# Query and key parts written at every stacked place, one reading transfer per half, and all attention transfers issued by Sync

### Which function is being tuned?

```python
q = jnp.einsum('oc,bct->bot', Wq, target) + bq[None, :, None]
k = jnp.einsum('oc,bcs->bos', Wk, source) + bk[None, :, None]
v = jnp.einsum('oc,bcs->bos', Wv, source) + bv[None, :, None]
# reshaped to (b, HEADS, HEAD_DIM, t)
dot = jnp.einsum('bhdt,bhds->bhts', q, k) / math.sqrt(HEAD_DIM)
mask = target_mask[:, :, :, None] * source_mask[:, :, None, :]
dot = mask * dot - (1.0 - mask) * NEG
amap = jax.nn.softmax(dot, axis=-1) * mask
out = jnp.einsum('bhts,bhds->bhdt', amap, v)
...
x = x + xattn(layernorm(x), ctx, mask, mask, Wq, bq, Wk, bk, Wv, bv)
x = x + ffn(layernorm(x), gate_w, w1, w2)      # top 2 of 8 experts, silu(g) * u
```

### Which lines change?

The projection weights and biases are permuted on the host so that the channels of a unit come by dimension first, then by head. Device memory now holds the stacked layout itself (`stack_d`): each part is stored at all of its six places, with a repeated source, in three transfers for q and three for k, twice the bytes of before. One transfer for each half then reads the q and k stacks of four heads, and one more the mask rows, where there were eight. Every transfer that ACT issued in the attention moves to Sync, at set places between Sync's own.

```diff
-        split_d = dram("split_d", [2, 2, 3, D, UH, T], BF16)
-        mrow_d = dram("mrow_d", [2, B, T], BF16)
+        stack_d = dram("stack_d", [2, 2, len(PAIRS), D, UH, T], BF16)
+        mrow_d = dram("mrow_d", [B, 2, 4, T], BF16)
...
-        qs = [sb(f"qs{i}", [P, UH, T], BF16) for i in range(2)]
-        ks = [sb(f"ks{i}", [P, UH, T], BF16) for i in range(2)]
+        qk = [sb(f"qk{i}", [P, 2, UH, T], BF16) for i in range(2)]
+        qs, ks = ([t[:, side] for t in qk] for side in range(2))
...
-                for side, buf in ((0, qs[half(w)]), (1, ks[half(w)])):
-                    for first, n, part in RUNS:
-                        if side == 0:
-                            src = split_d[half(w), 0, part:part + 1, :, heads, :].broadcast_to([n, D, 4, T])
-                        else:
-                            src = split_d[half(w), 1, 0:n, :, heads, :]
-                        sp.dma_start(buf[D * first:D * (first + n), heads, :],
-                                     src.rearrange("i d h t -> i d (h t)")).then_inc(stacked[g].sem, 16)
-                    sp.dma_start(buf[BIAS_ROW:BIAS_ROW + 1, heads, :],
-                                 mrow_d[side:side + 1, batch(w):batch(w) + 1, :].broadcast_to([1, 4, T])
-                                 ).then_inc(stacked[g].sem, 16)
+                sp.dma_start(qk[half(w)][0:BIAS_ROW, :, heads, :],
+                             stack_d[half(w), :, :, :, heads, :].rearrange("s i d h t -> (i d) s h t")
+                             ).then_inc(stacked[g].sem, 16)
+                sp.dma_start(qk[half(w)][BIAS_ROW:BIAS_ROW + 1, :, heads, :],
+                             mrow_d[batch(w):batch(w) + 1]).then_inc(stacked[g].sem, 16)
+
+            def keep_split(w, side):
+                sp.wait_ge(split.sem, split.at(w - 2, (side, 3)))
+                for first, n, part in RUNS:
+                    if side == 0:
+                        src = parts[:, 0, part:part + 1, :].broadcast_to([P, n, T])
+                    else:
+                        src = parts[:, 1, 0:n, :]
+                    sp.dma_start(stack_d[half(w), side, first:first + n].rearrange("i d h t -> (d h) i t"), src
+                                 ).then_inc(split_kept.sem, 16)
...
# Sync, unit(u); store_product, load_product, store_x1, store_recip and load_recip
# are ACT's functions of before with act replaced by sp
                     stack(u + 1, 1)
+                if has(u - 1):
+                    store_product(u - 1, 1)
...
+                if has(u - 1):
+                    load_product(u)
+                if has(u - 2):
+                    store_x1(u)
                 if has(u + 2):
...
-                    for side in range(2):
-                        sp.wait_ge(split.sem, split.at(u, (side, 3)))
-                        for i in range(3):
-                            sp.dma_start(split_d[half(w), side, i].rearrange("d h t -> h d t"),
-                                         parts[:, side, i, :]).then_inc(split_kept.sem, 16)
+                    keep_split(w, 0)
+                if has(u - 1):
+                    store_recip(u)
+                if has(u + 2):
+                    keep_split(u + 2, 1)
+                if has(u):
+                    store_product(u, 0)
+                if has(u - 1):
+                    load_recip(u)
+                if has(u + 2):
                     sp.wait_ge(split_kept.sem, split_kept.at(u, "split"))
-                    stack(w, 0)
+                    stack(u + 2, 0)
...
# ACT, unit(u)
-                    if s == 0 and has(u - 2):
-                        store_x1(u)
-                    if s == 1 and has(u - 1):
-                        load_product(u)
...
-                    if s == 4 and has(u - 1):
-                        store_recip(u)
-                    if s == 6 and has(u - 1):
-                        load_recip(u)
...
# host
+    def by_dim(a):
+
+        return a.reshape(-1, 2, UH, D).transpose(0, 1, 3, 2).reshape(-1, C)
+
```

More of the change, by code:

```diff
@@ L159, in build @@
         attention(nc, load_expert, x, ctxt, mask, maskc, maskd, wq, wk, wv, bq, bk, bv, gate, ident, ut, iotas,
-                  out, split_d, mrow_d, pv_d, recip_d, routed_d, idf, counts, io, tab, ends, pairi, pad)
+                  out, stack_d, mrow_d, pv_d, recip_d, routed_d, idf, counts, io, tab, ends, pairi, pad)
         experts(nc, load_expert, wring, weights_in, out, routed_d, idf, tab, ends, pairi)
 def attention(nc, load_expert, x, ctxt, mask, maskc, maskd, wq, wk, wv, bq, bk, bv, gate, ident, ut, iotas,
-              out, split_d, mrow_d, pv_d, recip_d, routed_d, idf, counts, io, tab, ends, pairi, pad):
+              out, stack_d, mrow_d, pv_d, recip_d, routed_d, idf, counts, io, tab, ends, pairi, pad):
     st = ExitStack()
@@ L266, in attention @@
         split_kept = Count(sem("split_kept"), of(2, "split"), 6 * 16)
-        stacked = [Count(sem(f"stacked{g}"), of(2 - g, "g"), 16 * (2 * len(RUNS) + 2)) for g in range(2)]
+        stacked = [Count(sem(f"stacked{g}"), of(2 - g, "g"), 32) for g in range(2)]
         vmade = Count(sem("vmade"), of(0, "v"))
@@ new lines, in store_product, with store_x1 @@
+            def store_product(u, g):
+                sp.wait_ge(pv_out.sem, pv_out.at(u, g))
+                if (due := den_in.at(u - 1, "d")) is not None:
+                    sp.wait_ge(den_in.sem, due)
+                if (due := post_in.at(u - 1, "p")) is not None:
+                    sp.wait_ge(post_in.sem, due)
+                sp.dma_start(pv_d[half(u), g].rearrange("h r t -> (h r) t"), ov[:, g, :]
+                             ).then_inc(pv_kept[g].sem, 16)
+            def store_x1(u):
+                v = u - 2
+                sp.wait_ge(post.sem, post.at(u - 1, "x1"))
+                sp.dma_start(out[rows(v), :], x1[:, half(v), :]).then_inc(x1_kept.sem, 16)
@@ new lines, in load_product @@
+            def load_product(u):
+                v = u - 1
+                product = pv_d[half(v)].rearrange("g h r t -> (g h) r t")
+                for g in range(2):
+                    sp.wait_ge(pv_kept[g].sem, pv_kept[g].at(v, "g"))
+                if (due := rec_made.at(u - 1, "r")) is not None:
+                    sp.wait_ge(rec_made.sem, due)
+                sp.dma_start(den[:, :], product[:, D, :].rearrange("h (j t) -> h j t", t=32)
+                              ).then_inc(den_in.sem, 16)
+                if (due := post.at(u - 1, "x1")) is not None:
+                    sp.wait_ge(post.sem, due)
+                sp.dma_start(num[:, :], product[:, 0:D, :]).then_inc(post_in.sem, 16)
+                sp.dma_start(xr[:, :], x[rows(v), :]).then_inc(post_in.sem, 16)
@@ new lines, in store_recip, with load_recip @@
+            def store_recip(u):
+                sp.wait_ge(rec_made.sem, rec_made.at(u, "m"))
+                sp.dma_start(recip_d[half(u - 1)].rearrange("h (j t) -> (h j) t", t=32), rec[:, 1, :]
+                              ).then_inc(rec_kept.sem, 16)
+            def load_recip(u):
+                sp.wait_ge(rec_kept.sem, rec_kept.at(u, "k"))
+                if (due := post.at(u - 1, "mul")) is not None:
+                    sp.wait_ge(post.sem, due)
+                sp.dma_start(rb[:, :], recip_d[half(u - 1)].rearrange("h (o t) -> h o t", o=1)
+                              .broadcast_to([UH, D, T])).then_inc(rb_in.sem, 16)
@@ L387, in _ @@
             sp.wait_ge(ones_made, 4)
-            sp.dma_start(mrow_d.rearrange("w b t -> b w t"), mrow[:, :, :]).then_inc(mrow_kept, 16)
-            sp.wait_ge(mrow_kept, 16)
+            for side in range(2):
+                sp.dma_start(mrow_d[:, side], mrow[:, side:side + 1, :].broadcast_to([B, 4, T])
+                             ).then_inc(mrow_kept, 16)
+            sp.wait_ge(mrow_kept, 32)
             for i in range(4):
@@ L395, in _ @@
                 unit(u)
+            for g in range(2):
+                sp.wait_ge(pv_kept[g].sem, pv_kept[g].total())
+            sp.wait_ge(x1_kept.sem, x1_kept.total())
             sp.wait_ge(plan, 2)
@@ L518, in product_out @@
                 nc.scalar.activation(ov[:, g, :], pvb[:, :], ACT.Copy).then_inc(pv_out.sem, 1)
[L519 to L560, removed]
             def transposed_out(u):
@@ L608, in _ @@
                 unit(u)
-            for g in range(2):
-                act.wait_ge(pv_kept[g].sem, pv_kept[g].total())
-            act.wait_ge(x1_kept.sem, x1_kept.total())
         @block.vector
@@ L1356 @@
         "maskd": np.tile(f32("mask_Bx1x2048_fk1").reshape(B, D, 32).transpose(1, 0, 2), (UH, 1, 1)),
-        "wq": f32("L0_xattn_Wq").T, "wk": f32("L0_xattn_Wk").T, "wv": f32("L0_xattn_Wv").T,
+        "wq": by_dim(f32("L0_xattn_Wq").T), "wk": by_dim(f32("L0_xattn_Wk").T), "wv": f32("L0_xattn_Wv").T,
         "maskc": f32("mask_Bx1x2048_fk1").reshape(B, 4, P).transpose(2, 0, 1),
-        "bq": f32("L0_xattn_bq").reshape(2, P).T, "bk": f32("L0_xattn_bk").reshape(2, P).T, "bv": f32("L0_xattn_bv"),
```

(2 more changed lines are left out.)

### What did one profiled run look like?

One profiled execution on the slowest core, in us unless ns is written; L12 is line 12 of the kernel. 1 busy time (PEld: TensorE's weight loads), 2 busy tenths in 40 slices (PEclk: granted clock), 3 DMA queues, 4 the chain that ended last, 5 costly groups with the idle time before them and its releaser, 6 DMA issues. The chain is left out here.

```text
span 1047.7 us, 13045 instructions
## 1 busy us (share of the span) xinstructions
PE 847.7 (81%) x3720; PEld 371.2 (35%) x3721; DVE 546.1 (52%) x1133; ACT 312.8 (30%) x615; POOL 368.3 (35%) x380
## 2 busy tenths in 40 slices
PE   2077978988988788789888888515999999999995
PEld 0022323322332232233233222213555555555552
DVE  3084767767777578667767875241232323322222
ACT  0003554544455345355445556400000000000000
POOL 6244225535634635734733622230111111111111
PEclk9567998998999899999999999856999999999998
DMA  6422553654654645654453442232353544544332
GB/s 170 118 65 65 151 161 117 177 149 129 195 153 123 183 112 161 186 141 106 143 151 101 123 131 78 89 114 66 61 137 66 143 104 99 143 107 96 60 60 40
DMA packets 73257, 125.08 MB, mean 119 GB/s; under 512 B 15712, under 2 KB 29552, under 8 KB 73208
## 3 DMA queue, kind: packets, MB, share of 16 engines
q1 hardware_dynamic: 39432, 69.65, 24.7%
q10 hardware_dynamic: 26032, 36.98, 11.7%
q0 software_dynamic: 7744, 17.86, 8.9%
HBM read 77.34 MB, written 46.72 MB: 118 GB/s over the span
## 5 line engine op out<-in xcount | busy, mean ns | idle before, releaser
L697 DVE TENSOR_REDUCE mx<-tile 128x2 f32<-128x1024 f32 x256 | 306.6, 1216 | 125.6 <-PE tile L975 121.7
L585 ACT ACTIVATE pr<-sc 128x512 f32<-128x512 f32 x512 | 267.7, 603 | 271.7 <-PE sc L962 271.2
L975 PE MATMUL tile<-ks,qs 97*128 97x512 bf16 x512 | 164.2, 414 | 38.3 <-DMA ks<-mrow_d 28.1
L962 PE MATMUL sc<-qs,ks 100*128 100x512 bf16 x512 | 164.2, 402 | 36.8 <-DMA qs<-mxt 27.7
L1265 POOL DMA_INDIRECT out_dram<-y,ids x36 | 56.1, 1558 | 283.9 <-DVE ids L1190 279.8
L991 PE MATMUL pvb<-pr,vp 128*32 128x512 f32 x1024 | 142.0, 628 | 0.0
L485 POOL TENSOR_TENSOR att<-num,rb 128x512 f32<-128x512 f32 x16 | 20.2, 1265 | 270.0 <-DMA rb<-recip_d 270.0
L1315 PE MATMUL dp<-wring,at 128*128 (+1 forms) x216 | 102.2, 609 | 13.4 <-DVE at L1200 13.4
L1245 ACT ACTIVATE sg<-gp 128x352 f32<-128x352 f32 x36 | 16.7, 463 | 292.0 <-PE up L1294 292.0
L975 PEld LDWEIGHTS tile<-ks,qs 97*128 97x128 bf16 x512 | 41.8, 102 | 171.6 <-DVE mx L697 71.5
L962 PEld LDWEIGHTS sc<-qs,ks 100*128 100x128 bf16 x512 | 49.2, 103 | 141.5 <-ACT pr L585 64.7
(11 more groups left out here) (117 smaller groups left out, 731.0 us busy)
## 6 DMA issues: line engine op xcount, KB each, us to landing
split_d<-parts SPq DMA_DIRECT2D x96, 128.0 KB
wring<-w_dram SPq DMA_DIRECT2D x32, 352.0 KB, 5.1
xl<-routed_d ACTq DMA_DIRECT2D x38, 257.0 KB, 2.7
pv_d<-ov ACTq DMA_DIRECT2D x32, 256.0 KB, 3.6
qs<-split_d SPq DMA_DIRECT2D x32, 192.0 KB
ks<-split_d SPq DMA_DIRECT2D x32, 192.0 KB
xin<-x_dram SPq DMA_DIRECT2D x16, 256.0 KB, 9.6
cin<-ctxt_dram SPq DMA_DIRECT2D x8, 512.0 KB, 4.9
```

Of the source, the lines that this page charges most:

```text
L585: nc.scalar.activation(pr[s % 2][:, j, :], sc[(32 * u + 4 * s + j) % NSC][:, :], ACT.Exp, scale=SCALE).then_inc(exped.sem, 1)
L697: dve.tensor_reduce(mx[:, 2 * j:2 * j + 2], t[:, :, :], X, ALU.max, negate=True).then_inc(drained.sem, 1)
L962: nc.tensor.matmul(sc[(32 * u + 4 * s + j) % NSC][:, :], ks[half(u)][0:ALL_ROWS, h, c * P:c * P + P], qs[half(u)][0:ALL_ROWS, h, :], start ...
L975: last = nc.tensor.matmul(t[:, i, :], qs[half(w)][0:RAW_ROWS, h, c * P:c * P + P], ks[half(w)][0:RAW_ROWS, h, :], start=True, stop=True)
```

### What were the times without the change?

| | |
|---|---|
| median of 3 runs | 1050.11 us (1049.32 to 1053.42) |
| profiled execution, its own time | 1049.48 us |
| profiled execution, span | 1047.7 us |
| PE (TensorE) busy | 847.7 us, 81% |
| DVE (VectorE) busy | 546.1 us, 52% |
| ACT (ScalarE) busy | 312.8 us, 30% |
| POOL (GpSimd) busy | 368.3 us, 35% |
| mean granted TensorE clock | 0.917 of full |
| moved by DMA | 125.08 MB, mean 119 GB/s |
| split_d<-parts | 96 transfers of 128 KB, on Sync |
| qs and ks<-split_d | 192 transfers of 192, 128 or 64 KB, on Sync |

### What was predicted before the run?

The prediction took TensorE to set the attention's pace, VectorE in step behind it. Start 4, steady units 1.5 and end 3 us made 8.5 us off 1050.1, about 1041.6; it expected 1042 us, range 1030 to 1053.

### Did it help?

Run time went down by 4.1%.

The kernel after took 1007.71 us (median of four runs, 1003.11 to 1011.33) beside 1050.17 us for the kernel before. The ratio is 0.9588, with a 95% interval from 0.9544 to 0.9632: 4.1% faster.

A forecast was written before the change was run, and what follows sets the result against it.

The forecast's parts named there:

- The steady units: Units in mid-attention: the maxima's transfers meet fewer others and ACT's queue holds no transfers between exponentials, 1 to 2 us off.
- the one wait on a transfer that comes back each unit: In the attention, PE's wait for the maxima's transfer, given as 27.7 us in 11 places.
- The stacked reads off the path: In the attention, the stacked reads are late only once; in the steady units PE never waits for them.
- The start: PE's wait for the first stack, 13.9 us: reads issued in one go, sooner, ahead of the second half's; 4 us off.
- The end: Last units: Sync issues the load of rb right behind the product's store, ACT 4.5 us after; about 3 us kept.
- ACT's issues and Sync's: Each attention unit: twelve fewer issues on Sync and ACT's seven gone, mostly free time off the path.
- The strongest way to the other side: Sync's one queue or 768 KB more stores a unit delays maxima or first half's stack: 1 us in 16 units, 1058 us.

### Why was the prediction wrong?

**The main cause.** The kernel before read q's stack from repeated sources, three, two or one copies of 16 rows at a time, and the read with three copies ran on three of the 16 DMA engines. Chains of 4,096-byte packets, 159 ns each when they ran alone, were left on a few engines when most others had finished. At the end of each unit, three small transfers carry the maxima for which TensorE waits, and at the two borders whose packet records were read they were under way while two or three such chains ran. They landed up to 7.8 us after their issue, where 1.8 us are enough on empty DMA engines. With nothing changed but q's reads, each repeated one replaced by plain reads of 16 rows, the kernel took 1008.7 us beside 1047.4 us. That is 0.963 (0.958 to 0.967), and the whole change has 0.959 (0.954 to 0.963). It did so with the same bytes, more transfers, and ACT issuing as before, and its fifteen steady units took 530.7 us where the kernel before took 564.7 and the kernel after 534.0. The repeated reads cost this much only in the order of before: put back into the kernel after, among fewer and earlier transfers and with the load of rb (the reciprocals of the denominators) farther ahead, they lost 7.5 us at the start and nothing in the steady units (533.9 us). So there the change removed the cost in two ways, of which each was enough, and what in the second did it, fewer transfers or the place of rb, stays open.

**The steady units: 1.5 us was forecast, 30.7 us came.** This is the step that failed: "the one wait on a transfer that comes back each unit" was named, with its 27.7 us, and then only 1.5 us of it were put down to the other transfers that it meets, without a reason. But that wait stood in 11 places, the longest 5.3 us: a fixed cost would show in all 16 units, with one length. Between the maxima's copy and the next scores lay 3.9 us in the best units and up to 9.3 us in the worst. What was above 3.9 us added up to 29.1 us, which is time behind other traffic, and after the change it is 1.6 us. The other 3 us are a balance: PE was busy for 10.8 us less, with 21 us less at the 1.2 GHz level of its clock, and waited some 8 us more for VectorE. The step missed that 8 KB which land in 1.8 us at best and in 7.8 us at worst point to other traffic, and that the windows before them have to be asked what that traffic is.

**The stacked reads off the path.** It was said that in the steady units PE never waits for them. That is so by the releasers: no wait names them. Yet in the order of before they set the border's length through the transfers behind them. A read that nobody waits for can still be the cost.

**The start: 4 us forecast, 7.4 us came.** The direction was right, and the reason mostly wrong: fewer issues were to bring it. With six reads of q instead of three, the first matmul still came at 43.9 us instead of 50.1. With the repeated source put back into the kernel after, at five transfers for a half, it came at 49.2. The evenness of q's reads made most of it: the whole change has the first matmul 8.4 us sooner, the six plain reads alone have it 6.2 us sooner, with eleven transfers for a half where there were eight. The rest was not taken apart.

**The end: 3 us forecast, 3.3 us came** in the profiled executions. Sync did issue the load of rb 0.4 us after the product's store where ACT took 4.5 us. But the move to Sync alone shows only 0.9 us there, as much as the new stacking alone with ACT's issues, and Sync's order with q's repeated reads on the new layout shows 2.8 us. So the size came out in two traces of three with Sync's order, and its cause isn't shown.

**ACT's issues and Sync's.** The count was off: ACT issued eight transfers a unit, not seven, and as Sync takes them over, Sync issues only four fewer a unit and not twelve. Moving them was counted as nearly free, and that holds only beside the even reads. Alone the move gave 0.982 (0.975 to 0.988), on top of the new stacking nothing that can be measured (0.9586 without it, 0.9588 with it). It gained by shortening the same borders: PE's wait for the maxima fell from 27.7 to 12.3 us.

**The strongest way to the other side** was that 768 KB more of stores a unit and one queue would delay the maxima. The bytes did grow (46.72 to 59.36 MB written), and the DMA engines were nevertheless empty for three microseconds ahead of the border looked at. The steady units didn't pay for the bytes.

The Trainium skill's page "DMA: Bandwidth & Descriptors" ("Why a DMA increments its semaphore by 16 and not by 1") says that a transfer issued by Sync or ACT runs on the largest number of engines, up to 16, that divides the slowest dimension of both sides that isn't 1, and on the lowest-numbered ones. By that rule three copies give three engines and two copies two, always the same first ones, and one copy gives 16. The trace agrees with three chains for the read with three copies (a busy share of 0.18) and with a busy share of 1.00 once the read with one copy is under way. The two chains that are left at the borders fit engines that served both repeated reads. Which engines they are, no record here shows.

### What carries over to other kernels?

When a small transfer on the path has a spread of landing times, ask what else the DMA engines hold at that moment: a busy share of 2/16 or 3/16 that lasts for microseconds can be a transfer on few engines. Try such a transfer with many rows as its outermost dimension on both sides: here repeated sources with two or three copies in front were better issued as plain transfers of 16 rows, which took Sync some 0.4 us each. A wait whose length varies between equal units points to queueing, and what is above its shortest value is worth an experiment. And put the old form back into the new kernel too: here that showed that the steady units had a second remedy.

### What did the runs show of the hardware?

- A read of 48 rows of 4,096 bytes with three repeated copies in front moved 74 GB/s on three chains of packets of 159 ns. The same kind of rows without repetition (96 partitions of q and k in one transfer) moved 225 GB/s in its first full microsecond.
- Issuing it cost Sync 0.79 us the first time (the median over q's three kinds of read was 0.66), against 0.42 us for k's reads without repetition, and 0.33 us for the first read of 768 KB.
- A transfer of 8 KB landed 1.8 us after its issue on empty DMA engines, and 7.8 us after it at a border where first three and then two chains of 4,096-byte packets ran.
- 12.6 MB more of stores in 16 units cost no time that can be measured: the new stacking, with them and with fewer reads, ran at 0.9586 and q's plain reads without them at 0.9628, and the intervals overlap.
